# A gated cross-attention and BitNet-FFN block: transposed scores earlier, FFN slots shifted, ternary weights made before their transposes

## The edit

The constants move the schedule: `UP` and `DOWN` are one slot earlier, so that there are 19 slots instead of 20 (with B = 8). `scores_at` puts `scores_b` and `exps` half a slot earlier; the maxima's turn goes from place 2 to place 1, and `values` and `outputs` follow. In GpSimd's list the splits of the keys come after the queries of batch 2. A weight tensor is now scaled and rounded in place by GpSimd in two halves, made ternary by ScalarE's sign of the rounded value less the magic number, and then transposed in bf16 in six units of four row blocks, which VectorE copies out of PSUM; the units lie in slots 3 to 5 instead of 1 to 4. The first three `down` products share bank 6.

```diff
     HALF = HID // 2
-    UP, DOWN = B + 2, B + 4
+    UP, DOWN = B + 1, B + 3
+    OFF = KV // 2
     SLOTS = DOWN + B
     MEAN = 1.0 / (HID * E)
-    WR = 2
+    WR = NB // 2
     WU = NB // WR
...
     WARM = (12, 4, 2)
-    WC = 4
-    K_BANK = (4, 5, 6, 4)
-    SUM_AT = {(0, 3): 0, (1, 2): 1, (2, 1): 2}
+    RH = HID * E // P // 2
+    K_BANK = (4, 6, 6, 6)
+    KEYS_AT = {(1, 2): 1, (1, 3): 2, (2, 0): 3}
+    SUM_AT = {(0, 3): 0, (1, 0): 1, (1, 1): 2}
+    SIGN_AT = {(2, 3): 0, (3, 2): 1, (4, 2): 2}
+    ROUND_AT = (1, 2, 3)
     XG = ((0, 1), (1, 2), (2, 4), (4, 8))
...
+        w_tern = [sb(f"w{i}_tern", [P, HID * E // P], BF16) for i in range(3)]
         gvT = sb("gvT", [P, 2, KC, NB, P], BF16)
...
         turns = []
-        w_at = {(1, 3): 0, (1, 5): 1, (1, 6): 2, (1, 7): 3, (2, 3): 4, (2, 4): 5, (2, 6): 6, (3, 0): 7, (3, 4): 8,
-                (3, 6): 9, (4, 4): 10, (4, 6): 11}
-        gamma_at = {(1, 0): 0, (2, 0): 1, (2, 7): 2}
+        w_at = {(3, 5): 0, (3, 7): 1, (4, 5): 2, (4, 7): 3, (5, 4): 4, (5, 6): 5}
+        gamma_at = {(1, 0): 0, (1, 5): 1, (2, 0): 2}
         for k in range(SLOTS):
...
             if k == 4:
-                at[1] = ("bias", 0)
+                at[2] = ("bias", 0)
             if 1 <= k <= B:
-                at[2] = ("max", k - 1)
+                at[1] = ("max", k - 1)
             if 6 <= k < B + 6:
...
+        def free_after(n):
+            return sum(t[0] != "w" for t in order[:n])
...
+        def y_bank(t):
+            return 7 if t >= 3 and t % 2 else 6
+        def scores_at(k, u):
+            n = KV * (k - 1) + u - OFF
+            return (n // KV, n % KV) if 0 <= n < KV * B else None
...
+            def round_weights(i, half):
+                cols = slice(half * RH, (half + 1) * RH)
+                pool.wait_ge(wgam_step, 2 * (i + 1))
+                nc.gpsimd.tensor_scalar(w_sb[i][:, cols], w_sb[i][:, cols], w_gam[:, 2, i:i + 1], MAGIC,
+                                        ALU.mult, ALU.add).then_inc(w_rounded, 1)
...
                 split_q(1, i)
-            for i in range(4):
-                split_k_rest(i)
             norm1_scales(2, 0)
...
             for k in range(SLOTS):
-                units = [turn[1] for turn in turns[k] if turn and turn[0] == "w"]
-                group = {1: 3, 3: 4}.get(k)
+                group = {1: 3, 2: 4}.get(k)
                 t = k - UP - 1
...
                         split_q(k + 2, i)
-                        if i - 2 < len(units):
-                            ternary(units[i - 2])
-                if k == 1:
+                if k == 0:
+                    for i in range(4):
+                        split_k_rest(i)
                     value_tiles()
...
                     attend(k - 3, 1)
-                for n in units[3:]:
-                    ternary(n)
+                if k in ROUND_AT:
+                    for half in range(2):
+                        round_weights(ROUND_AT.index(k), half)
                 if UP <= k < UP + B:
...
+            def sign_weights(i):
+                act.wait_ge(w_rounded, 2 * (i + 1))
+                nc.scalar.activation(w_tern[i][:], w_sb[i][:], ACT.Sign, bias=neg_magic[:]).then_inc(w_signed, 1)
...
                     for u in (2 * p, 2 * p + 1):
-                        if turns[k][u]:
+                        if turns[k][u] and turns[k][u][0] != "w":
                             evacuate(turns[k][u])
-                        if 2 <= k < B + 2:
-                            exps(k - 2, u)
+                        if scores_at(k, u):
+                            exps(*scores_at(k, u))
                     if p == 1 and k + 1 < B:
                         queries(k + 1)
-                    if k == 1 and p < 3:
-                        keys(p + 1)
+                    if (k, p) in KEYS_AT:
+                        keys(KEYS_AT[k, p])
                     if (k, p) in SUM_AT:
                         sum_weights(SUM_AT[k, p])
-                    if UP <= k < UP + B and p % 2 == 0:
+                    if (k, p) in SIGN_AT:
+                        sign_weights(SIGN_AT[k, p])
+                    if UP <= k < UP + B and p % 2 == 1:
                         silu(2 * (k - UP) + p // 2)
-                    b = k - 3
-                    if 0 <= b < B and p == 0:
+                    b = k - 2
+                    if 0 <= b < B and p == 3:
                         act.wait_ge(pv_full, 2 * b + 2)
...
                         nc.scalar.activation(oT[:, b % 2, :], ps[:, 6, :], ACT.Copy).then_inc(oT_done, 1)
-                    if 0 <= b < B and p == 1:
+                    b = k - 3
+                    if 0 <= b < B and p == 0:
                         act.wait_ge(o_full, b + 1)
...
+            def move_weights(n):
+                which, r = n // WU, n % WU * WR
+                dve.wait_ge(misc_full, turn_no[("w", n)] + 1)
+                if which == 2:
+                    dst = outT[:, r:r + WR, :].rearrange("p r d -> p (r d)")
+                    src = misc_b
+                else:
+                    dst = gvT[:, which, :, r:r + WR, :].rearrange("p c r h -> p c (r h)")
+                    src = misc_b.rearrange("p (c n) -> p c n", c=KC)
+                nc.vector.tensor_copy(dst, src).then_inc(w_done, 1)
...
                     dve.wait_ge(y_out[t % 2], 16 * (t // 2))
-                nc.vector.scalar_tensor_tensor(y[:, t % 2, :], ps[:, 6 + t % 2, 0:E], hgam[:, t, 6:7], x2[:, t, :],
+                nc.vector.scalar_tensor_tensor(y[:, t % 2, :], ps[:, y_bank(t), 0:E], hgam[:, t, 6:7], x2[:, t, :],
                                                ALU.mult, ALU.add).then_inc(y_done, 1)
...
                     if turn and turn[0] == "w":
-                        clip_weights(turn[1])
+                        move_weights(turn[1])
                     if turn and turn[0] == "gamma":
...
             for k in range(SLOTS):
-                pair = {0: 2, 2: 3}.get(k)
+                pair = {1: 2, 2: 3}.get(k)
                 t = k - UP
...
                 x_scales(k - 5, 6)
+                if 3 <= k < B + 3:
+                    denominators(k - 3)
                 if k < B:
...
                     hidden(0)
-                if 3 <= k < B + 3:
-                    denominators(k - 3)
                 if 0 <= t < B:
...
+                    if order[turn_no[turn] - 1][0] == "w":
+                        pe.wait_ge(w_done, order[turn_no[turn] - 1][1] + 1)
                 if kind == "gamma":
...
                     which = n // WU
+                    pe.wait_ge(w_signed, which + 1)
                     for i in range(WR):
...
+                                src = w_tern[2][:].rearrange("p (c h r) -> p c r h", c=KC, r=NB)[:, c, r, :]
+                                at = i * KC + c
                             else:
...
+                                src = w_tern[which][:, r * E + c * P:r * E + (c + 1) * P]
+                                at = c * WR + i
+                            last = nc.tensor.transpose(misc_b[:, at * P:(at + 1) * P], src, ident_b[:])
                 elif kind == "xq":
...
                     pe.wait_ge(k_rest, 4)
-                if j == 3:
-                    pe.wait_ge(k_ready, 1)
+                if j >= 2:
+                    pe.wait_ge(k_ready, j)
                 for i in range(2 * PAIRS):
...
                 n = KV * b + q
-                if n == 0:
-                    pe.wait_ge(k_ready, 4)
+                if q == 0:
+                    pe.wait_ge(max_out[b % 2], 32 * (b // 2 + 1))
                 if n >= 2:
...
                 pe.wait_ge(exp_done, KV * b + PAIRS * (half + 1))
+                if half == 0 and b == 0:
+                    pe.wait_ge(k_ready, 4)
+                    pe.wait_ge(v_done, 4)
                 if half == 0 and b >= 1:
...
                     pe.wait_ge(o_done, B)
-                if t == 1:
-                    pe.wait_ge(misc_free, len(order))
-                if t >= 2:
+                elif t < 3:
+                    pe.wait_ge(y_done, t)
+                elif t == 3:
+                    pe.wait_ge(misc_free, free_after(len(order)))
+                else:
                     pe.wait_ge(y_done, t - 1)
...
                         pe.wait_ge(hqT_done, 2 * t + r // HB + 1)
-                    last = nc.tensor.matmul(ps[:, 6 + t % 2, 0:E], hqT[:, t % 2, r, :], outT[:, r, :], start=(r == 0), stop=(r == NB - 1))
+                    last = nc.tensor.matmul(ps[:, y_bank(t), 0:E], hqT[:, t % 2, r, :], outT[:, r, :], start=(r == 0), stop=(r == NB - 1))
                 last.then_inc(y_full, 1)
...
                             turn_of(turns[k][u])
-                        if 2 <= k < B + 2:
-                            if u == 0:
-                                pe.wait_ge(max_out[k % 2], 32 * ((k - 2) // 2 + 1))
-                                if k == 2:
-                                    pe.wait_ge(v_done, 4)
-                            scores_b(k - 2, u)
```

(46 more changed lines are left out.)

## The computation

```python
def bit_linear(x, w, b):
    gamma_x = jnp.clip(jnp.max(jnp.abs(x), axis=-1, keepdims=True), 1e-05, None)
    scale_x = 127.0 / gamma_x
    x_dq = jnp.clip(jnp.round(x * scale_x), -128.0, 127.0) / scale_x
    gamma_w = jnp.clip(jnp.mean(jnp.abs(w)), 1e-05, None)
    w_dq = jnp.clip(jnp.round(w / gamma_w), -1.0, 1.0) * gamma_w
    return jnp.einsum('bsd,hd->bsh', x_dq, w_dq) + b

x = x + jnp.tanh(g_xattn[0]) * attention(layernorm(x), ctx_512, ctx_512)   # softmax(q k^T / sqrt(8)) v
h = layernorm(x)                                                          # [8, 128, 256]
gate = jax.nn.silu(bit_linear(h, gate_w, gate_b))                         # 1024 hidden
val = bit_linear(h, val_w, val_b)
x = x + jnp.tanh(g_ffn[0]) * bit_linear(gate * val, out_w, out_b)
```

## The kernel as it stood

| what | value |
|---|---|
| time, median of 2 runs | 154.41 us (153.83 to 154.98) |
| profiled execution | 152.94 us, span 151.2 us |
| TensorE busy | 123.8 us (82%) |
| VectorE busy | 113.7 us (75%) |
| ScalarE busy | 92.0 us (61%) |
| GpSimd busy | 93.8 us (62%) |
| ScalarE, sum of a weight tensor (128x2048), L515 | 3 of 1904 ns |
| TensorE, fp32 transposes of weights, L954 | 48 of 327 ns |
| ScalarE, scaling and rounding of a unit, L504 | 12 of 688 ns |
| VectorE, clip of a unit, L698 | 12 of 434 ns |
| GpSimd, unit to bf16, L415 | 12 of about 617 ns |
| VectorE, row maxima, L674 | 32 of 1212 ns |
| VectorE, PSUM copy of bf16 queries (128x1024), L651 | 8 of 685 ns |

### One profiled run, no edit

How to read it: one execution, slowest core, us unless ns; L and a number is a source line. 1 busy time by engine, 2 the same in 40 slices (tenths; PEclk the granted TensorE clock), 3 DMA queues, 4 the chain that set the end, 5 groups by cost and what they waited for, 6 DMA issues and landing times.

```text
span 151.2 us, 3079 instructions
## 1 busy us (share of the span) xinstructions
PE 123.8 (82%) x995; PEld 64.7 (43%) x999; DVE 113.7 (75%) x282; ACT 92.0 (61%) x173; POOL 93.8 (62%) x168
## 2 busy tenths in 40 slices
PE   4964989459989894978888989797998899999552
PEld 4943769345556343316344423132323344443331
DVE  6986983955699957495998996542798978877881
ACT  3141635947999883478787889878544265335441
POOL 5349886579087197368985367844656875557610
PEclk9999556975899998677999999999999999999999
DMA  5699400000000000000000000000000011110112
GB/s 119 138 387 409 168 0 4 0 0 11 0 2 6 4 0 4 4 0 4 0 8 0 1 10 7 7 0 0 0 0 7 0 35 35 35 37 4 35 35 69
DMA packets 5236, 5.99 MB, mean 40 GB/s; under 512 B 2533, under 2 KB 4709, under 8 KB 4965
## 3 DMA queue, kind: packets, MB, share of 16 engines
q1 hardware_dynamic: 4181, 5.54, 10.9%
q10 hardware_dynamic: 1040, 0.26, 0.8%
HBM read 4.60 MB, written 1.05 MB: 37 GB/s over the span
## 4 chain that ended last, share of the span: by engine, by line
PE 42%; DVE 18%; ACT 13%; POOL 12%; issue 11%; DMA 3%; ACTq 0%; POOLq 0%; DVEq 0%
PE ps L1038 6%; PE ps L1059 5%; PE ps L1025 5%; DVE neg_max L674 5%; PE ps L1013 4%; PE ps L1061 4%; PE ps L954 3%; ACT probs L523 3%; PE ps L1086 3%; PE ps L1001 3%; DMA ctx_sb<-in_ctx 3%; ACT oT L515 2%; PE ps L1092 2%; PE ps L1072 2%; ACT w_round L504 2%
## 5 line engine op out<-in xcount | busy, mean ns | idle before, releaser
L674 DVE TENSOR_REDUCE neg_max<-ps 128x8 f32<-128x1024 f32 x32 | 38.8, 1212 | 3.9 <-PE ps L1013 3.7
L523 ACT ACTIVATE probs<-ps 128x512 f32<-128x512 f32 x64 | 34.8, 592 | 4.7 <-PE ps L1025 4.0
L1025 PE MATMUL ps<-q_stack,k_stack 50*128 50x512 bf16 x64 | 17.4, 411 | 4.4 <-ACT probs L523 3.9
L583 ACT ACTIVATE hqT<-ps 128x512 bf16<-128x512 bf16 x16 | 8.7, 594 | 19.2 <-PE ps L1072 19.2
L1059 PE MATMUL ps<-gvT,xqT 128*128 128x512 bf16 x60 | 18.4, 382 | 1.7 <-DVE w_sb L783 1.1
L1038 PE MATMUL ps<-probs,v_tiles 128*32 128x512 f32 x128 | 18.6, 655 | 0.3 <-ACT probs L523 0.3
L1013 PE MATMUL ps<-k_stack,q_stack 48*128 48x128 bf16 x256 | 14.5, 236 | 4.4 <-DVE neg_max L674 3.6
L1013 PEld LDWEIGHTS ps<-k_stack,q_stack 48*128 48x128 bf16 x256 | 9.0, 101 | 18.0 <-issue 17.3
L783 DVE TENSOR_TENSOR w_sb<-gate,ps 128x512 f32<-128x512 f32 x16 | 10.9, 680 | 5.2 <-ACT gate L530 5.2
L398 POOL TENSOR_SCALAR w_sb<-w_sb,hgam 128x1024 f32<-128x1024 f32 x7 | 7.9, 1122 | 10.0 <-DVE hgam L807 10.0
L504 ACT ACTIVATE w_round<-ps,w_gam 128x512 f32<-128x512 f32 x12 | 8.2, 688 | 7.9 <-PE ps L954 7.8
(11 more groups left out here) (117 smaller groups left out, 243.5 us busy)
## 6 DMA issues: line engine op xcount, KB each, us to landing
w_sb<-in_L_ffn_gate_w SPq DMA_DIRECT2D x1, 1024.0 KB, 9.4
w_sb<-in_L_ffn_val_w SPq DMA_DIRECT2D x1, 1024.0 KB, 12.4
w_sb<-in_L_ffn_out_w SPq DMA_DIRECT2D x1, 1024.0 KB, 11.7
out<-y SPq DMA_DIRECT2D x8, 128.0 KB, 1.7
x_sb<-in_x SPq DMA_DIRECT2D x1, 512.0 KB, 10.4
ctx_sb<-in_ctx ACTq DMA_DIRECT2D x1, 256.0 KB, 3.9
x_sb<-in_x SPq DMA_DIRECT2D x2, 128.0 KB, 3.3
x_sb<-in_x SPq DMA_DIRECT2D x1, 256.0 KB, 4.0
```

What stands on the lines that cost most here:

```text
L523: nc.scalar.activation(probs[:, n % PRING, :], ps[:, 4 + n % 2, :], ACT.Exp, scale=SCALE).then_inc(exp_done, 1)
L674: nc.vector.tensor_reduce(neg_max[:, b % 2, :].rearrange("s (e pg) -> s e pg", e=2)[:, :, p * G:(p + 1) * G], ps[:, at:at + 2, :].rearrang ...
L1025: nc.tensor.matmul(ps[:, 4 + n % 2, :], k_stack[row:row + ROWS, b, p, :], q_stack[row:row + ROWS, b, p * G * S:(p + 1) * G * S], start=Tru ...
```

## On the chip

The kernel now needs 3.3% more time.

| kernel | median us | lowest to highest us | ratio to before, 95% interval |
|---|---|---|---|
| before | 153.89 (10 runs) | 152.65 to 155.52 | |
| after | 161.84 (11 runs) | 157.81 to 163.44 | 1.0326 (1.0248 to 1.0405) |

The changed kernel is slower.

A forecast was written before the change was run, and what follows sets the result against it. The handing over of ternary weights between engines, not one engine, was taken to bound the four weight slots; 4.8 - 1 + 3.4 = 7.2 us off 154.4 us gave about 147 us, predicted as 147.3 us, between 141.5 and 153.

The forecast's parts named there:

- The weight work of slots 1 to 4 becomes cheaper by 4.8 us: Slots 1 to 4, 11.7 us each before, were put at about 10.5 us each: 4 x 1.2 = 4.8 us gained.
- the granted clock of 0.66: TensorE's average granted clock, as a share of full speed, that the forecast read for the four slots with weight work.
- GpSimd's four writes of weights in the chain: GpSimd's outT writes in the weight slots, where the chain was said to stand with splits and attention work queued behind.
- Two units in slot 5 cost 1 us: Slot 5, free of weight turns before at 7.6 us, now carries two weight units: about 1 us lost.
- One slot less at the end gains 3.4 us: At the end one steady FFN slot of 4.74 us goes, less some 1.3 us for another overlap slot: 3.4 us gained.
- the added overlap slot: One more slot where attention and FFN overlap, already full on VectorE (4.93 of 5 us), charged some 1.3 us.
- The way to the other side, 158 us by the maxima's round trip: TensorE waits 1 us for the maxima's transfer in each of eight slots: about 158 us; slower by over 2% had 0.12.
- The lower clock that it also named: In the slower case TensorE drops to 0.66 of its clock more often, costing some 3 us.
- the round trip by itself: Transposed scores start three places after the maxima's transpose instead of six, so TensorE may wait 1 us in eight slots.

## Review

### Why the prediction was wrong

147.3 us were forecast, with a range of 141.5 to 153 us; 161.84 us were measured, and 153.89 before. The main cause is the order of the lists, in two places: the single PSUM bank for two weight units a slot, and the FFN begun a slot earlier without moving what VectorE must then wait for. With one weight unit a slot and the FFN put back to its old slot, and the rest of the change kept, the kernel took 148.16 us (ratio to before 0.9715, 0.9632 to 0.9797). In the profiled runs, 10.1 us apart, slot 5 lost 6.2 us and what follows it 6.9; the slots before gained 3.0.

**The weight work of slots 1 to 4 becomes cheaper by 4.8 us: right in direction, not isolated.** These slots took 44.5 us in the changed kernel and 46.6 before, a gain of 2.1 us. With one unit a slot they took 42.4 us, but then only two of the six units lie in them. No run put the old weight work back, so what it is worth, and what the transposed scores half a slot earlier are worth in the 148.16 us, is not shown. Two readings that the forecast took for the limit of these slots were too strong: the granted clock of 0.66 is that of 65 to 70 us alone, where the four slots have 0.83, and GpSimd's four writes of weights in the chain are of 0.6 us each.

**Two units in slot 5 cost 1 us: the step that failed first.** Slot 5 took 13.8 us where it had taken 7.6, a loss of 6.2 us. The forecast counted the units' work, 685 ns a copy, and not their place. A second unit writes the bank of the first, and VectorE's copy of the first lies behind the slot's last two row maxima of 1.2 us each, so TensorE, with scores behind that unit in its list, stood 2.20, 2.04 and 2.23 us in slots 3 to 5. After the third stand its granted clock was at 0.50, the 1.2 GHz level, until about 81 us. With one unit a slot the stands were gone, slot 5 took 8.6 us, and the kernel 153.73 us instead of 161.84 (4.3 us less by the ratios); with the copy moved ahead of the last row maxima and the same two units a slot, stands of 1.36, 0.74 and 1.10 us were left and it took 156.43 us.

**One slot less at the end gains 3.4 us: failed in sign.** From the last transposes of queries, in slot 6, to the end the changed kernel took 80.4 us, and 73.5 before. Two things were missed. First, in the slot in which the FFN's first hidden tile comes, GpSimd quantises it ahead of normalising the next batch. The kernel before has batch 7 there, whose scales VectorE takes up only a slot later; with the FFN a slot earlier it is batch 6, for which no such delay was made. VectorE stood 2.20 us, TensorE behind it 4.53 us, and the clock was at 0.50 until some 132 us, with the first two down projections 8.84 us apart instead of 5.74. Putting off these scales alone gave 157.03 us, with 73.7 us from slot 6 on, and on top of one unit a slot 150.07 instead of 153.73, with intervals apart. Second, even so the earlier FFN gained nothing: with one unit a slot and the scales put off, slot 6 to the end took 76.2 us, and 74.3 with the FFN put back. Counted from slot 6, the first hidden tile was then quantised 2.3 us earlier, but the way from the first to the third down projection took 14.7 us instead of 10.7, with the clock at 0.50 for 7 us of it where it was 1.00 with the FFN put back. The sum charged the added overlap slot 1.3 us for VectorE's load; it put the stands between the engines there, and the low clock, at nothing.

**The way to the other side, 158 us by the maxima's round trip: right in direction, less than half the loss, wrong in cause.** The only stand of TensorE put down to that transfer took 0.40 us, where 1 us in each of eight slots was supposed. The lower clock that it also named came, but about other stands.

On the clock, the Trainium skill ("TensorE: Matmul & The Clock Gate", section "What's actually happening") says that the array has a half-rate and a full-rate state and that a hardware monitor of its activity chooses between them. On the two states the trace agrees: the granted clock read 1.00 up to 115 us and 0.50 from 116 us, within the stand of 4.53 us; what chooses, no run here shows. On the order, the same page's section "Architectural detail: the array is 16× 32×32, not 1× 128×128" says that VectorE takes its instructions strictly first in, first out; the trace agrees, with 2.20 us in which VectorE stood for one input while a hidden product whose inputs were there waited behind it.

What stays open is which stands are followed by a fall of the clock, and for how long: those of 2.20 and 2.04 us were not in the profiled run of the changed kernel, and one of 1.36 us was in the kernel with the copy moved ahead; about the same stand of 4.53 us the clock was low for 17 us in the changed kernel and for 7 us with one unit a slot. So why it fell behind the first hidden tile in all five profiled runs with the earlier FFN, and in none of the three with the FFN a slot later, is open too. The low clock from 15 to 35 us, at 0.50 also where the kernel before had 0.95 from 25 to 30, wasn't tried either, nor was the round trip by itself.

### What to carry to other kernels

When engines work through lists in order and share one bank, cost a moved piece of work by what stands in the lists between its producer and its consumer, not by its duration; here six copies of 0.68 us cost 8.1 us by the medians (4.3 by the ratios) through their places, and giving each its own slot got that back. When a stage is moved by a slot, look for every rule that names the old alignment (here the delay for the last batch alone) and move it too. A stage that starts earlier has gained nothing until its end is earlier too: here the first tile came 2.3 us sooner, and 4.0 us were lost by the third. And compare two profiles from a place up to which both programs are the same: here three runs of the same instructions reached slot 6 up to 4 us apart, with the clock low in different places.

### What the runs showed of the hardware

A stand of TensorE can cost more than its length. With the same two units in slot 5, the slot took 13.8 us with a stand of 2.23 us and the clock at 0.50 for 10 us behind it, and 9.7 us with a stand of 1.10 us and the clock at 1.00: 4.2 us for 1.1 us less of standing. And a tiny VectorE cast (128x2) that took 0.17 us elsewhere took 1.07 us at 112.12 us, beside GpSimd's pass of 1.11 us at 112.05, and ended with it; the kernel before shows the same, 1.06 us at 111.55 beside a pass of 1.11 us at 111.48. What holds it was not tried. The line of the changed kernel:

```profile
112.12 1.07 DVE L786 CAST xq<-gam 128x2 bf16<-128x2 f32 x1
```
